# Order of the attention work on TensorE taken from a search over a model of three engines

## What was changed

`schedule` no longer places units by a running estimate at fixed places. `Orders.best` builds the whole order of scores, units and value products step by step, keeping the 60 best partial orders by the time lost on TensorE in a model that has TensorE, ScalarE, VectorE and their banks. A unit may be placed at most 3 us of work before it is due, and the model charges it the wait for its bank; it pays a small price for each microsecond late. The product of a pair of steps with the values may come from the moment that its scores are issued to four scores later, with the denominators of a finished block right behind it. ScalarE's copy of a finished block and VectorE's and GpSimd's work on the denominators follow these places. The instructions and their sizes stay as they are. In the diff the body of the old `schedule`, shown above, is left out.

```diff
@@ -498,7 +499,7 @@
 
 
 DEN_AFTER, INVERT, SPREAD, NORMALISE, STORE = 2, 1, 2, 3, 7
-SUMS_AT = {ST * g + FIRST_STEP[j + 1] + DEN_AFTER: (g, j) for g in range(NG) for j in range(QB) if (g, j) != (NG - 1, QB - 1)}
+SUMS_BEHIND = {ST * g + FIRST_STEP[j + 1] + DEN_AFTER: (g, j) for g in range(NG) for j in range(QB) if (g, j) != (NG - 1, QB - 1)}
 
 
...
@@ -523,11 +524,13 @@
 ROWS_BEHIND, ROWS_EARLY = 8, 3
 
 
-ORDER = ((0, 1, 2, "values", 3), (0, 1, 2, 3))
-T_MATMUL, T_MASK, T_VALUES, T_TURN, T_LOAD = 0.235, 0.07, 0.82, 0.1, 0.1
-T_TO_READ, T_TO_WRITE = 0.5, 0.06
+T_MATMUL, T_MASK, T_VALUES, T_TURN = 0.235, 0.06, 0.82, 0.1
+T_TO_VALUES, T_FROM_VALUES, T_SECOND = 0.17, 0.13, 0.1
+T_TO_READ, T_TO_WRITE = 0.28, 0.05
 T_EXP, T_EXP_END, T_MAX, T_MAX_END = 0.48, 0.6, 0.6, 0.68
-T_AHEAD, T_BEHIND = 2.0, 4.0
+T_NEGATE, T_ROWS, T_ROWS_COPY = 2.6, 0.3, 0.52
+T_AHEAD, LATE_COST = 3.0, 0.05
+VALUES_BEHIND, KEPT = 4, 60
 
...
@@ -539,10 +542,11 @@
     t, at = 0, []
     for S, (g, s, j, kt) in enumerate(ALL_STEPS):
         at.append([])
-        for item in ORDER[S % 2]:
-            at[-1].append(t)
+        for item in ((0, 1, 2, 3, "values") if S % 2 else range(HG)):
+            if item != "values":
+                at[-1].append(t)
             if item == "values":
-                t += 2 * T_VALUES * widths(j, kt) + 2 * T_TURN + (4.5 * T_VALUES if S in SUMS_AT else 0)
+                t += 2 * T_VALUES * widths(j, kt) + 2 * T_TURN + (4.5 * T_VALUES if S + 1 in SUMS_BEHIND else 0)
             else:
                 t += T_MATMUL * widths(j, kt) + (T_MASK if kt >= 4 * j else 0)
     return at
...
@@ -584,69 +588,198 @@
     for n, (_, release, _) in enumerate(jobs[lead:], lead):
         now = max(now + max(0, min((due - now) / (m - n + 1) for m, (_, _, due) in enumerate(jobs[n:], n))), release)
         when.append(now)
-    return at, [job for job, _, _ in jobs], lead, when
+    return at, jobs, lead, when
+
+
+State = namedtuple("State", "pe act dve last behind_values n v i exp_end step_end bank_end copied copied_by sums order")
+
+
+class Orders:
+
+
+    def __init__(self):
...
+        for S, (_, _, j, kt) in enumerate(ALL_STEPS):
+            for h in range(HG):
+                self.work.append(self.work[-1] + self.score_time(j, kt))
+        self.unit_work = [0]
+        for job, _, _, _ in self.left:
+            self.unit_work.append(self.unit_work[-1] + self.job_time(job))
+        self.values_work = [0]
+        for v in range(self.pairs):
+            own = T_VALUES * sum(widths(*ALL_STEPS[S][2:]) for S in (2 * v, 2 * v + 1))
+            self.values_work.append(self.values_work[-1] + own + self.sums_time(v + 1))
+
+    def score_time(self, j, kt):
+        return T_MATMUL * widths(j, kt) + (T_MASK if kt >= 4 * j else 0)
+
+    def job_time(self, job):
+        if job[0] == "rows":
+            return T_ROWS
+        _, _, _, n, _, masked = UNITS[job[2]][job[3]]
+        return T_MATMUL * n / BLK + (T_MASK if masked else 0)
+
+    def sums_time(self, v):
+        if 2 * v not in SUMS_BEHIND:
+            return 0
+        j = SUMS_BEHIND[2 * v][1]
+        own = sum(widths(j, kt) for kt in range(key_tiles(j)) if adder(j, kt) == "matmul")
+        return T_VALUES * (1 + (CHAINS if j else 0) + own) + T_TURN
+
+    def slot_free(self, x, S):
+
+        if S < SLOTS:
+            return True
+        g, _, j, kt = ALL_STEPS[S - SLOTS]
+        return S - SLOTS < 2 * x.v and (adder(j, kt) != "matmul" or QB * g + j < x.sums)
+
+    def turned(self, x):
+
+        if x.last == "values":
+            return T_FROM_VALUES, 0
+        return (T_SECOND if x.behind_values == 0 else 0), x.behind_values + 1
+
+    def unit(self, x):
+        job = self.left[x.i][0]
+        turn, behind = self.turned(x)
+        pe = max(x.pe, x.bank_end[0] + T_TO_WRITE) + turn + self.job_time(job)
+        if job[0] == "rows":
+            act = max(x.act, pe + T_TO_READ) + T_ROWS_COPY
+            return x._replace(pe=pe, act=act, last="scores", behind_values=behind, i=x.i + 1, order=(x.order, "unit"),
+                              bank_end=x.bank_end[1:] + (act + T_EXP_END - T_EXP,))
+        _, _, _, n, _, _ = UNITS[job[2]][job[3]]
+        dve = max(x.dve, pe + T_TO_READ) + 0.07 + (T_MAX - 0.07) * n / BLK
+        last = job[3] == len(UNITS[job[2]]) - 1
+        return x._replace(pe=pe, dve=dve + (T_NEGATE if last else 0), last="scores", behind_values=behind, i=x.i + 1,
+                          order=(x.order, "unit"), bank_end=x.bank_end[1:] + (dve + T_MAX_END - T_MAX,))
+
+    def score(self, x, S, h):
+        _, _, j, kt = ALL_STEPS[S]
+        turn, behind = self.turned(x)
+        pe = max(x.pe, x.exp_end[0] + T_TO_WRITE) + turn + self.score_time(j, kt)
+        act = max(x.act, pe + T_TO_READ) + 0.06 + (T_EXP - 0.06) * widths(j, kt)
+        end, copied = act + T_EXP_END - T_EXP, x.copied
+        if x.n + 1 == x.copied_by:
+            act += T_ROWS_COPY
+            copied = act + T_TO_WRITE
+        return x._replace(pe=pe, act=act, last="scores", behind_values=behind, n=x.n + 1, copied=copied, order=(x.order, "score"),
+                          exp_end=x.exp_end[1:] + (end,), step_end=x.step_end + ((end,) if h == HG - 1 else ()))
+
+    def values(self, x):
+
+        ready, second = (end + T_TO_WRITE for end in x.step_end[0:2])
+        pe = max(x.pe, ready, second - T_VALUES, x.copied) + (0 if x.last == "values" else T_TO_VALUES)
+        for S in (2 * x.v, 2 * x.v + 1):
+            pe = max(pe, second if S % 2 else ready) + T_VALUES * widths(*ALL_STEPS[S][2:])
+        v, dve, banks, sums, copied_by = x.v + 1, x.dve, x.bank_end, x.sums, x.copied_by
+        if v < self.pairs and ALL_STEPS[2 * v][3] == 0:
+            copied_by = x.n + 1
+        if 2 * v in SUMS_BEHIND:
+            pe = max(pe, banks[0] + T_TO_WRITE) + self.sums_time(v)
+            dve = max(dve, pe + T_TO_READ) + T_MAX
+            banks, sums = banks[1:] + (dve + T_MAX_END - T_MAX,), sums + 1
+        return x._replace(pe=pe, dve=dve, last="values", v=v, step_end=x.step_end[2:], bank_end=banks, copied_by=copied_by,
+                          sums=sums, order=(x.order, "values"))
+
+    def following(self, x):
+
+        S, h = divmod(min(x.n, self.scores - 1), HG)
+        more = x.n < self.scores
+        values_may = x.v < self.pairs and x.n >= max(2 * HG * (x.v + 1), x.copied_by)
+        if values_may and x.n >= 2 * HG * (x.v + 1) + VALUES_BEHIND:
+            return [self.values(x)]
+        out = [self.values(x)] if values_may else []
+        must = False
+        if x.n and x.i < len(self.left):
+            _, due, latest, release = self.left[x.i]
+            must = not more or S >= latest
+            if must or due - self.at[S][h] <= T_AHEAD and self.at[S][h] >= release:
+                out.append(self.unit(x))
+        if more and not must and self.slot_free(x, S):
+            out.append(self.score(x, S, h))
+        return out
+
+    def lost(self, x):
+
+        late = 0
+        if x.i < len(self.left):
+            S, h = divmod(min(x.n, self.scores - 1), HG)
+            late = max(0, self.at[S][h] - self.left[x.i][1])
+        return x.pe - self.work[x.n] - self.unit_work[x.i] - self.values_work[x.v] + LATE_COST * late
+
+    def best(self):
+
+        kept = [State(0, 0, 0, "scores", 9, 0, 0, 0, (0,) * S_RING, (), (0,) * M_BANKS, 0, 0, 0, None)]
+        for _ in range(self.scores + self.pairs + len(self.left)):
+            found = {}
+            for x in kept:
+                for y in self.following(x):
+                    alike = (y.n, y.v, y.i, y.last, round(y.act - y.pe, 1), round(y.dve - y.pe, 1))
+                    lost = self.lost(y)
+                    if alike not in found or lost < found[alike][0]:
+                        found[alike] = (lost, y)
+            kept = [y for _, y in sorted(found.values(), key=lambda pair: pair[0])[:KEPT]]
+        order, x = [], min(kept, key=lambda x: x.pe).order
+        while x:
+            x, kind = x
+            order.append(kind)
+        return reversed(order)
 
 
 def schedule():
...
+    orders = Orders()
+    ring, places = list(orders.first), [[[] for _ in range(HG)] for _ in ALL_STEPS]
+    n = v = 0
+    sums_at = {}
+    for kind in orders.best():
+        if kind == "score":
+            here = places[n // HG][n % HG]
+            n += 1
+        elif kind == "unit":
+            here.append(("bank", len(ring)))
+            ring.append(orders.left[len(ring) - orders.lead - len(sums_at)][0])
+            here.append(("values", v))
+            v += 1
+            if 2 * v in SUMS_BEHIND:
+                here.append(("bank", len(ring)))
+                ring.append(("denominators", *SUMS_BEHIND[2 * v]))
+                sums_at[(n - 1) // HG] = SUMS_BEHIND[2 * v]
+    return ring, range(orders.lead), places, sums_at
+
+
+BANK_JOBS, FIRST_JOBS, PLACES, SUMS_AT = schedule()
+
...
+
+def bank_places(places):
+    return [p for what, p in places if what == "bank"]
+
+
```

(76 more changed lines are left out.)

## The program it belongs to

```python
x = x + xattn(ctx_1024, layernorm(x), ...)      # 16 heads of 32, D = 512
x = x + ffn(layernorm(x), ...)

def xattn(kv, q, Wq, bq, Wk, bk, Wv, bv, Wo, bo):
    qh, kh, vh = heads(q @ Wq.T + bq), heads(kv @ Wk.T + bk), heads(kv @ Wv.T + bv)
    scores = einsum('bhqd,bhkd->bhqk', qh, kh) * hd ** -0.5
    scores = where(arange(Lkv)[None, :] <= arange(Lq)[:, None], scores, -inf)
    out = einsum('bhqk,bhkd->bhqd', softmax(scores), vh)
    return out.reshape(B, Lq, D) @ Wo.T + bo
```

## Baseline

| | us |
|---|---|
| median of 3 runs (lowest to highest) | 3199.61 (3195.72 to 3200.17) |
| the profiled execution: its time, its span | 3196.54, 3194.9 |
| busy over the span: TensorE, VectorE, ScalarE, GpSimd | 2996.2, 1813.1, 1518.6, 1620.7 |
| scores on TensorE: in the stretch 340 to 360, last seen in 2180 to 2200 | 30 matmuls, 5 matmuls |
| busy in 1400 to 1600: TensorE, VectorE, ScalarE, GpSimd | 199.47, 160.09, 121.23, 149.72 |
| busy in 600 to 800: TensorE, VectorE, ScalarE, GpSimd | 198.54, 140.35, 129.67, 174.25 |
| busy in 2000 to 2200: TensorE, VectorE, ScalarE, GpSimd | 186.30, 68.16, 121.61, 171.87 |
| ScalarE's longest wait in 500 to 2250: an exponential for its score | 511.6 |

### Its profile

One profiled execution on the slowest core, in us unless ns is written; L12 is line 12 of the kernel. 1 busy time (PEld: TensorE's weight loads), 2 busy tenths in 40 slices (PEclk: granted clock), 3 DMA queues, 4 the chain that ended last, 5 costly groups with the idle time before them and its releaser, 6 DMA issues. The chain is left out here.

```text
span 3194.9 us, 42271 instructions
## 1 busy us (share of the span) xinstructions
PE 2996.2 (94%) x15688; PEld 1722.8 (54%) x15688; DVE 1813.1 (57%) x3439; ACT 1518.6 (48%) x2861; POOL 1620.7 (51%) x699
## 2 busy tenths in 40 slices
PE   7977999999999999999999999996858999999996
PEld 6865555554455554555544555532644666555653
DVE  3365888875687774788755788701642333233333
ACT  2232355666555666556666556663224333433332
POOL 1011167779567799467787577797531110111110
PEclk9988799999999999999999999997978999999998
DMA  4559234458544559344568344454983110111000
GB/s 184 201 182 269 77 101 115 113 121 177 142 116 105 122 120 208 108 116 101 122 146 170 110 118 98 112 117 122 321 270 89 53 53 1 53 54 53 27 27 14
DMA packets 133283, 384.04 MB, mean 120 GB/s; under 512 B 12224, under 2 KB 28096, under 8 KB 111584
## 3 DMA queue, kind: packets, MB, share of 16 engines
q0 software_dynamic: 36192, 222.05, 26.9%
q1 hardware_dynamic: 90048, 148.07, 17.0%
q10 hardware_dynamic: 6848, 11.31, 1.2%
HBM read 124.03 MB, written 79.17 MB: 64 GB/s over the span
## 5 line engine op out<-in xcount | busy, mean ns | idle before, releaser
L859 ACT ACTIVATE pT<-s_bank 128x512 f32<-128x512 f32 (+5 forms) x2176 | 1088.7, 581 | 722.7 <-PE s_bank L1019 548.0
L878 DVE TENSOR_REDUCE row_max<-m_bank 128x1 f32<-128x512 f32 (+4 forms) x2240 | 1258.5, 626 | 296.0 <-PE m_bank L972 166.0
L797 POOL TENSOR_TENSOR part_sum<-part_sum,pT 128x2048 f32<-128x2048 f32 x236 | 1103.3, 4675 | 119.4 <-ACT pT L859 112.0
L1019 PE MATMUL s_bank<-q_sb,k_sb 104*128 104x512 f32 (+3 forms) x2176 | 864.9, 426 | 18.6 <-ACT pT L859 15.8
L972 PE MATMUL m_bank<-k_sb,q_sb 96*128 96x512 f32 (+4 forms) x2240 | 811.9, 408 | 26.1 <-DMA q_sb<-qT_hi 20.8
L1019 PEld LDWEIGHTS s_bank<-q_sb,k_sb 104*128 104x128 f32 x2176 | 412.8, 192 | 295.9 <-ACT pT L859 205.6
L972 PEld LDWEIGHTS m_bank<-k_sb,q_sb 96*128 96x128 f32 x2240 | 423.7, 196 | 209.5 <-DVE row_max L878 118.9
L1036 PE MATMUL o_bank<-pT,v_sb 128*32 128x512 f32 (+5 forms) x4352 | 503.4, 580 | 0.0
L1421 POOL TENSOR_TENSOR f_var_eps<-f_mean_var,eps 128x4 f32<-128x4 f32 x8 | 1.6, 203 | 583.9 <-DVE f_mean_var L1585 583.9
L797 POOL TENSOR_TENSOR part_sum<-pT 128x2048 f32<-128x2048 f32 x28 | 127.8, 4564 | 266.9 <-ACT pT L859 216.7
L1036 PEld LDWEIGHTS o_bank<-pT,v_sb 128*32 128x32 f32 (+1 forms) x4352 | 114.0, 110 | 231.7 <-issue 146.5
(11 more groups left out here) (196 smaller groups left out, 3371.0 us busy)
## 6 DMA issues: line engine op xcount, KB each, us to landing
moved_sum<-pT POOLq DMA_DIRECT2D x168, 1024.0 KB, 7.0
q_sb<-qT_hi SPq DMA_DIRECT2D x64, 256.0 KB, 5.0
k_sb<-kT_hi SPq DMA_DIRECT2D x48, 256.0 KB, 8.6
qT_hi<-q_hi POOLq DMA_DIRECT2D x8, 1024.0 KB, 6.9
qT_lo<-q_lo POOLq DMA_DIRECT2D x8, 1024.0 KB, 9.0
q_sb<-qT_lo SPq DMA_DIRECT2D x32, 256.0 KB, 4.6
aT<-o_sb ACTq DMA_DIRECT2D x32, 256.0 KB, 5.1
a_in<-aT SPq DMA_DIRECT2D x8, 1024.0 KB, 9.2
```

What stands on the lines that cost most here:

```text
L797: pool.tensor_tensor(total, pT[:, slot(S - 1), :, q0:] if j and kt == 1 else total, pT[:, slot(S), :, q0:], ALU.add).then_inc(pool_added, 1)
L859: act.activation(pT[0:rows, slot(S), item, q0:], s_bank[(HG * S + item) % S_RING][0:rows, q0:], ACT.Exp, scale=SCALE).then_inc(exp_done, 1)
L878: dve.tensor_reduce(row_max[:, j % 2, r, h, c:c + 1], m_bank[p % M_BANKS][:, 0:n], AX_X, ALU.max).then_inc(unit_max, 1)
L1019: mm = pe.matmul(out[:, q0:], k_sb[0:R_END, h, at:at + P], q_sb[j % QBUFS][0:R_END, h, q0:], start=True, stop=kt < 4 * j)
```

## Timing with the edit

New time over old: 0.9843, so faster.

The new kernel takes 3145.51 us (median of 4, 3142.23 to 3151.81) against 3199.89 us for the kernel before (median of 4): 54.4 us less, a ratio of 0.9843 with a 95% interval of 0.9828 to 0.9858. Its profiled execution has a span of 3142.0 us, 52.9 us less than before.

The account below looks back on a forecast made before the run. TensorE bounds attention: of about 1840 us, 850 scores and units, 404 value products and 400 estimated make about 1655; some 40 go to the start, about 145 are stalls. Recovering 55 gives 3145 us, range 3080 to 3203.

Parts of the forecast that it names:

- 55 us of stalls recovered: Attention, TensorE's stream: point taken from an expected 50 to 70 us of recovered waiting, giving 3145 us.
- the wait: Attention: TensorE's weight loads wait 197 us for an exponential to free one of three score banks, an upper bound.
- stalls of 145 us in all: TensorE in attention: what is left of about 1840 us after about 1655 us of work and some 40 us of start.
- 400 us of estimates: TensorE's work in attention: narrow matmuls, masks, 32 denominator sums and turnaround for 272 pairs of value products, estimated together.
- a share of a third to a half: Part of TensorE's about 145 us of attention stalls that the search should recover: 50 to 70 us.
- One means that the sum named: Attention: a search that may move the value products, besides knowing bank times and holding units back, recovers 50 to 70 us.
- The banks of maxima: Attention: TensorE's weight loads wait 101 us for VectorE to free one, an upper bound since part is hidden.
- The way to the other side: Later value products keep six probability slots longer; GpSimd becomes the wait ending last, adding 25 us, 3225 us; slower 0.17.

## Review

### Why the prediction was right

The prediction said 3145 us, from 55 us of stalls recovered on TensorE in attention; the kernel took 3145.51 us, 54.4 us less than before. The stage, the engine and the wait were right. That the time came out within 1 us is luck, as the points below show.

**The main cause.** Most of the gain that is traced to a cause comes from where the units of maxima stand among the scores between two products with the values. ScalarE has to take eight exponentials in each such cycle, and it stands idle for about 2 us around the product. The old order put up to four units around the product and then scores in twos: the first scores came late, the last ones waited for one of three score banks. In the commonest cycle of the new order the scores leave evenly, one in 0.47 us, and 8 scores and 9 units take 6.02 us without such a wait. Putting nearly the old arrangement back in 92 such cycles, and nothing else, made those that repeat 6.41 us long in place of 6.03, and the kernel 31.6 us slower (3168.15 against 3136.52 us, both with the values at their fixed place). The old kernel's own such cycles take 6.66 us with one unit (0.235 us) more.

**What bounds the stage** was said rightly: TensorE's stream, through waits for score banks that ScalarE frees. The stage's lost time between full-width scores and units (the distance of their starts over the plain 0.235 us) fell from 168.6 to 112.0 us, by 56.6 us, a third. The prediction had stalls of 145 us in all, left over from a sum with 400 us of estimates in it, and chose a share of a third to a half. What was lost between scores and units alone is more than that, so the remainder was too small and the chosen share (55 of 145 us, 38%) a little too large, and the two errors offset each other. No run shows the 400 us.

**One means that the sum named failed.** It let the search gain also by moving the value products. With them put back at their fixed place the kernel took 3136.52 us, not slower than the new one; with them alone free 3184.06 us, 13.6 us under the kernel before. Their place is worth little by itself and nothing beside the order of the units. Without this means the gain was 61.2 us.

**The banks of maxima** were named beside the score banks as a loss to recover. Their wait grew, from 101.4 to 133.5 us, and the kernel became faster all the same, so a shorter wait for these banks was not what the change gained by.

**The way to the other side** was GpSimd, whose additions free the probability slots, as the last wait. It did not come: in 600 to 800 us GpSimd is busy 180.33 us of 200 (174.25 before), and still waited 232.0 us for exponentials in attention.

**Looking ahead matters.** With one partial order kept instead of 60, the same model of the engines put four units behind 119 value products and the kernel took 3206.18 us; the model and its new constants alone thus bring no gain. Swapping score, unit, score, unit to score, score, unit, unit cost only 11.4 us, so it is the mean pace over a few scores that counts. A rule of one unit behind each item reached the same 6.02 us cycles without a search but fell behind in the short blocks: runs of up to 19 units before a deadline waited for VectorE, TensorE's granted clock fell to 0.50 with six of them, and the kernel took 3214.54 us.

**Open:** the 92 cycles account for 31.6 us of the 61.2 us that the kernel gained with its values at their fixed place. Another 5.7 us is one block of the first group, 37.3 us before and 31.6 after in either kernel, where a run of nine units before a deadline and the half clock behind it are gone. The rest lies in cycles of other shapes, where the lost time fell too; they were not tried one by one.

### What to carry to other kernels

Where one engine feeds another through a short ring of buffers and also has filler work, spread the filler so that the fed engine gets its pieces at the pace at which it takes them, above all next to a long piece that gives it nothing; pairs that fit the ring cost little. Choose the order with some look-ahead and watch deadlines: filler put off comes back as a run at the slow consumer's pace, and here with half the clock behind it. Judge the stream by the distance of starts against the plain distance, since busy shares and summed waits did not show this gain.

### What the runs showed of the hardware

- A wait of a weight load is mostly hidden here: putting the old order back in 92 cycles added 81.9 us of waits for score banks (108.8 to 190.7 us), took 10.7 us off those for banks of maxima (119.6 to 108.9 us), and cost 31.6 us of time.
- With a long run of units, the later ones waiting for VectorE and 0.6 us apart or more, TensorE's granted clock fell from 1.00 to 0.50 (1.2 GHz). In a kernel with the old schedule held to one unit behind each item this came with six of the seven runs of eight or more units after 352 us and lasted some 10 us, in one case 6.7 us.
- A repeated gap at the same place of each cycle went away with no bank more, by order alone (two scores in a row that waited took 0.73 us to the next start, two that did not 0.46 us). The Trainium skill, page "Perfetto Trace Analysis", section "Optimization Strategy", says that gaps of this kind can mean that there is too little SBUF or PSUM for the next tile; here the banks were enough for a stream that came evenly.
- The matmul behind a late one can start late too: in one cycle with the old order put back the second of two scores in a row starts 0.40 us after the first, and the unit behind it another 0.34 us later, where 0.23 us is plain.
